# A fused attention kernel: preamble squares moved off GpSimd, denominators of the last batch summed from the probabilities, another queue order there

### What does this kernel compute?

```python
def attn(x):                       # L0_attn
    x = rmsnorm(x) * norm_w
    q, kv = x @ Wq, x @ Wkv        # 16 query heads, 8 key heads, 8 value heads
    q, k = l2norm(q) * (q_gamma + 1) * 8, l2norm(k) * (k_gamma + 1) * 8
    sim = tanh(q @ k.T / 50) * 50 * 64 ** -0.5
    sim = where(causal, -max, sim)
    return (softmax(sim) @ v) @ Wout

x = x + layernorm(attn(layernorm(x)))
x = x + layernorm(real(ifft(fft(layernorm(x)) @ w)) + bias)
```

### What does the change do?

The squares of pairs 1 and 3 of batch 0 go from GpSimd to ScalarE, and the centring of batch 1's tokens from GpSimd to VectorE. The sum of the squares of pairs 2 and 3 is issued inside batch 0, after the first scores, behind the transpose of batch 1's tokens. In the last batch VectorE makes no partial sums; TensorE sums every masked probability block for the denominators instead (10 blocks for each unit and head in place of 4). In that batch the norms' store and their first spread come after the denominators of the batch before on the DMA queue.

```diff
--- before.py
+++ after.py
@@ -49,7 +49,7 @@
     uses = [("xT", 0)]
     for i in range(PAIRS):
         uses += [("pj", 0, i, k) for k in range(3)] + [("first_ssq",)] * (i == 1) + [("ssq", 0, 0)] * (i == 2)
-    uses += [("v", 0, t) for t in range(T)] + [("ssq", 0, 1), ("xT", 1)]
+    uses += [("v", 0, t) for t in range(T)] + [("xT", 1), ("ssq", 0, 1)]
     for b in range(B):
         nb, prep = b + 1, b <= B - 2
         for i in range(PAIRS):
@@ -293,10 +293,11 @@
                 if post:
                     store_den(p, 2)
                     spread_den(p, 2)
-                store_norms(b, 1)
-                if post:
-                    spread_landed(p, 2)
-                spread_norms(b, 2)
+                if prep:
+                    store_norms(b, 1)
+                    if post:
+                        spread_landed(p, 2)
+                    spread_norms(b, 2)
                 if post:
                     load_residual(p)
                 if b <= B - 4:
@@ -305,6 +306,9 @@
                     store_den(p, 3)
                     spread_den(p, 3)
                     spread_landed(p, 3)
+                if not prep:
+                    store_norms(b, 1)
+                    spread_norms(b, 2)
                 spread_norms(b, 3)
                 store_den(b, 0)
                 spread_den(b, 0)
@@ -442,6 +446,23 @@
                                            stop=(t == T - 1))
                 mm.then_inc(written(*use)[0], 1)
 
+            def last_denominators(i):
+
+
+                q = UN * (B - 1) + G * i
+                use = ("den", B - 1, i)
+                wait(pe, mask_done, 4 * (q + G))
+                wait(pe, *vacant(*use))
+                for t in range(T):
+                    for j in range(t + 1):
+                        for g in range(G):
+                            for h in range(2):
+                                at = P_AT[j][h] + (t - j) * P
+                                rows = slice((2 * h + g) * TILE_C, (2 * h + g + 1) * TILE_C)
+                                mm = pe.matmul(bank_of(*use)[rows, 0:P], pick[:, t, :],
+                                               prob[(q + g) % P_BUFS][:, at:at + P], start=(t == 0), stop=(t == j == T - 1))
+                mm.then_inc(written(*use)[0], 1)
+
             def out_project(p):
                 pe.wait_ge(wo_ready, 1)
                 wait(pe, o_done, PAIRS * (p + 1))
@@ -541,6 +562,10 @@
 
 
                 p, nb = b - 1, b + 1
+                if b == 0 and i == 0:
+                    for k in range(2):
+                        pe.wait_ge(first_sq[k], 2)
+                    sum_squares(("ssq", 0, 1), (0, 1))
                 if prep:
                     project(nb, i)
                 if i == 0:
@@ -587,7 +612,7 @@
                     if prep:
                         values_of_pair(b, i, post)
                     elif i >= 1:
-                        denominators(b, i - 1)
+                        last_denominators(i - 1)
                     else:
                         denominators(p, PAIRS - 1)
                     scores(b, i, 1, 1)
@@ -617,16 +642,13 @@
             sum_squares(("ssq", 0, 0), (1,))
             project(0, 3)
             project_values(0, range(T))
-            for i in range(2):
-                pe.wait_ge(first_sq[i], 2)
-            sum_squares(("ssq", 0, 1), (0, 1))
             token_transpose(1)
             batches(iteration)
             x1_transpose(B - 2)
             mixing(B - 2)
             last_warm(LAST_WARM)
             values(B - 1, UN - 2)
-            denominators(B - 1, PAIRS - 1)
+            last_denominators(PAIRS - 1)
             values(B - 1, UN - 1)
             for g in range(G):
                 last_fan(g)
@@ -745,10 +767,21 @@
                     tanh(b, G * i + 1, 2)
 
             token_copy(0)
-            for i in range(PAIRS):
-                p_copy(0, i, range(3))
+            def first_squares(i):
+                for k in (1, 2):
+                    wait(act, *copied("pj", 0, i, k))
+                if i == 3:
+                    wait(act, *written("ssq", 0, 0))
+                act.activation(sq[1][:], raw[i][:], ACT.Square).then_inc(first_sq[1], 1)
+
+            p_copy(0, 0, range(3))
+            p_copy(0, 1, range(3))
+            first_squares(1)
+            p_copy(0, 2, range(3))
+            p_copy(0, 3, range(3))
             v_copy(0, range(T))
             token_copy(1)
+            first_squares(3)
             batches(iteration)
             exp(B - 1, UN - 1)
             x1_copy(B - 2)
@@ -845,18 +878,8 @@
                     if post and prep and i == 2:
                         rstd(1, p, EPS_LN)
 
-            def first_squares(i):
-                for k in (1, 2):
-                    wait(gp, *copied("pj", 0, i, k))
-                if i == 3:
-                    wait(gp, *written("ssq", 0, 0))
-                gp.tensor_tensor(sq[1][:], raw[i][:], raw[i][:], ALU.mult).then_inc(first_sq[1], 1)
-
             rstd(0, 0, EPS_RMS_LN)
-            first_squares(1)
             rstd(0, 1, EPS_RMS_LN)
-            center_tokens(1)
-            first_squares(3)
             batches(iteration)
             mask(B - 1, UN - 1)
             rstd(3, B - 2, EPS_LN)
@@ -867,10 +890,10 @@
 
         @block.vector
         def _(ve):
-            def center_first():
-                wait(ve, rs_done[0], 1)
-                for t in range(T):
-                    ve.tensor_scalar(xin[0][:, t, :], xin[0][:, t, :], ln[0][1][:, t, 0:1], ln[0][3][:, t:t + 1],
+            def center_first(m):
+                wait(ve, rs_done[0], m + 1)
+                for t in range(T):
+                    ve.tensor_scalar(xin[m][:, t, :], xin[m][:, t, :], ln[0][1][:, t, 0:1], ln[0][3][:, t:t + 1],
                                      ALU.subtract, ALU.mult).then_inc(x_centered, 1)
 
             def setup_weights():
@@ -1026,17 +1049,15 @@
                                    .rearrange("p t (h o) -> p t h o", o=1).broadcast_to([P, T, 2, DH]))\
                       .then_inc(fan_done, 1)
 
-            def weigh(b, i, groups=range(G)):
+            def weigh(b, i):
 
                 n = PAIRS * b + i
                 last = n == PAIRS * B - 1
                 wait(ve, o_done, n)
-                for g in groups:
+                for g in range(G):
                     wait(ve, av_done, G * n + g + 1)
                     wait(ve, *((last_spread, g + 1) if last else (spread_done[g], 32 * (n + 1))))
                     ve.tensor_tensor(og[g][:], acc[:, g, :], spread[:, g, :], ALU.mult).then_inc(og_done, 1)
-                if G - 1 not in groups:
-                    return
                 wait(ve, og_done, G * (n + 1))
                 if i == 0 and b >= 1:
                     wait(ve, *written("op", b - 1))
@@ -1125,7 +1146,8 @@
                         elif post:
                             weigh(p, i + 2)
                     if i >= 1:
-                        sums(b, G * i - 1)
+                        if prep:
+                            sums(b, G * i - 1)
                     elif post:
                         sums(p, UN - 1)
                     if not prep:
@@ -1151,7 +1173,8 @@
                             invert(p, PAIRS - 1)
                     if i == 0 and not prep:
                         inverse_norms(2 * b + 2, "ssq", b, 1)
-                    sums(b, G * i)
+                    if prep:
+                        sums(b, G * i)
                     if prep and i % 2 == 1:
                         floor_squares("ssq", nb, i // 2)
                     if i == 0:
@@ -1171,7 +1194,7 @@
                             second_residual(b - 2)
 
             token_stats(0)
-            center_first()
+            center_first(0)
             setup_weights()
             setup_gains()
             first_squares(0)
@@ -1180,14 +1203,13 @@
             inverse_norms(0, "first_ssq")
             token_stats(1)
             floor_squares("ssq", 0, 0)
+            center_first(1)
             inverse_norms(1, "ssq", 0, 0)
             first_squares(2)
             normalize(0, 0)
             floor_squares("ssq", 0, 1)
             batches(iteration)
-            weigh(B - 1, PAIRS - 2, (0,))
-            sums(B - 1, UN - 1)
-            weigh(B - 1, PAIRS - 2, (1,))
+            weigh(B - 1, PAIRS - 2)
             invert(B - 1, PAIRS - 1)
             mix_out(B - 2)
             y_stats(B - 2)
```

### Where does the old version spend its time?

The page is one execution under the profiler, slowest core; times in us unless marked ns, Lnnn a source line. Parts: engine busy times, 40 slices in busy tenths (PEclk is TensorE's granted clock), DMA queues, the critical chain, the costliest instruction groups (busy, mean ns, idle before and its releaser), DMA issues.

```text
span 578.9 us, 12053 instructions
## 1 busy us (share of the span) xinstructions
PE 541.7 (94%) x4555; PEld 299.7 (52%) x4555; DVE 438.5 (76%) x1017; ACT 432.0 (75%) x448; POOL 198.6 (34%) x383
## 2 busy tenths in 40 slices
PE   6788999999999999999999999999999999949993
PEld 4343555456454655456455645455454655526462
DVE  4786657886786778768986778859885788839976
ACT  2359888887889788987888788986988877853820
POOL 2514422261422533343323524243222314321433
PEclk9899999999999999999999999999999999979997
DMA  5225133433435143533526233433425323143111
GB/s 168 57 67 129 46 97 96 117 97 81 96 102 133 46 96 105 116 92 96 115 78 151 47 91 92 116 95 97 102 61 134 78 75 105 37 118 96 65 55 37
DMA packets 36471, 53.28 MB, mean 92 GB/s; under 512 B 4277, under 2 KB 23998, under 8 KB 36414
## 3 DMA queue, kind: packets, MB, share of 16 engines
q1 hardware_dynamic: 36414, 52.52, 36.0%
HBM read 47.26 MB, written 5.24 MB: 91 GB/s over the span
## 4 chain that ended last, share of the span: by engine, by line
PE 56%; DVE 18%; ACT 7%; issue 6%; DMA 3%; POOL 2%; SPq 1%; POOLq 0%; DVEq 0%; ACTq 0%
PE acc L420 24%; PE score L402 13%; PE bank L363 5%; PE bank L451 4%; PE bank L441 4%; ACT prob L697 3%; PE bank L371 3%; ACT prob L703 2%; DVE p_sum L1007 2%; DVE ln L935 2%; DVE p_sum L1010 2%; DVE xres L1055 2%; DVE og L1037 2%; PE bank L379 1%; DVE ysq L978 1%
## 5 line engine op out<-in xcount | busy, mean ns | idle before, releaser
L821 POOL TENSOR_SCALAR_AFFINE_SELECT prob<-prob 128x256 f32<-128x256 f32 x256 | 121.1, 506 | 276.0 <-ACT prob L703 276.0
L697 ACT ACTIVATE prob<-score 128x768 f32<-128x768 f32 (+1 forms) x192 | 163.0, 882 | 62.6 <-PE score L402 61.7
L402 PE MATMUL score<-raw 64*128 64x512 f32 (+3 forms) x1024 | 166.0, 453 | 2.6 <-ACT prob L697 2.6
L420 PE MATMUL acc<-prob,vs 128*64 128x512 f32 (+3 forms) x1024 | 146.5, 439 | 8.6 <-DVE og L1037 8.1
L703 ACT ACTIVATE prob<-prob 128x2560 f32<-128x2560 f32 x64 | 150.0, 2344 | 1.0
L420 PEld LDWEIGHTS acc<-prob,vs 128*64 128x64 f32 x1024 | 68.8, 138 | 100.7 <-issue 63.9
L402 PEld LDWEIGHTS score<-raw 64*128 64x128 f32 x1024 | 86.6, 188 | 48.5 <-issue 32.0
L363 PE MATMUL bank<-xT,w_c 128*128 128x512 f32 x192 | 98.0, 632 | 4.7 <-DVE ssg L954 2.9
L1018 DVE RECIPROCAL rden<-bank 128x128 f32<-128x128 f32 x32 | 30.6, 956 | 63.6 <-PE bank L441 63.6
L652 ACT COPY raw<-bank 128x512 f32<-128x512 f32 x96 | 56.1, 585 | 23.7 <-PE bank L363 23.6
L1037 DVE TENSOR_TENSOR og<-acc,spread 128x512 f32<-128x512 f32 x64 | 42.3, 685 | 36.0 <-DMA spread<-den_rows 34.5
(11 more groups left out here) (115 smaller groups left out, 468.2 us busy)
## 6 DMA issues: line engine op xcount, KB each, us to landing
scale<-rn_rows SPq DMA_DIRECT2D x64, 384.0 KB, 5.1
spread<-den_rows SPq DMA_DIRECT2D x124, 128.0 KB, 3.2
xin<-in_L_attn_tokens_dram SPq DMA_DIRECT2D x8, 256.0 KB, 5.5
xres<-in_L_attn_tokens_dram SPq DMA_DIRECT2D x8, 256.0 KB, 5.4
den_rows<-rden SPq DMA_DIRECT2D x31, 64.0 KB, 1.5
out_dram<-res SPq DMA_DIRECT2D x7, 256.0 KB, 5.3
rn_rows<-rn SPq DMA_DIRECT2D x17, 64.0 KB
prob<-in_L_attn_Wkv_dram SPq DMA_DIRECT2D x2, 256.0 KB, 3.9
```

The costliest lines, as they stand in the source:

```text
L402: mm = pe.matmul(s[:, h, at:at + N - j * P], kq[rows, 0, j * P:(j + 1) * P], kq[rows, 1 + g, j * P:N], start=True, stop=True)
L420: mm = pe.matmul(acc[h * DH:(h + 1) * DH, g, j * P:N], vs[j][b % V_BUFS][:, head * DH:(head + 1) * DH], prob[q % P_BUFS][:, P_AT[j][h]:P_A ...
L697: act.activation(prob[q % P_BUFS][:, at:at + 2 * w].rearrange("p (g n) -> p g n", g=2), score[(UNITS * k + u) % 2][:, :, 0:w], ACT.Tanh).t ...
L821: gp.affine_select(out=blk, in_=blk, compare_op=ALU.is_ge, fill=0.0, base=0, pattern=[[0, 2], [1, P]], channel_multiplier=-1).then_inc(mas ...
```

### How long did it take before?

| | before |
|---|---|
| median of 3 runs | 583.01 us (581.13 to 584.76) |
| profiled execution, its own time | 580.59 us |
| its span | 578.9 us |
| PE busy | 541.7 us, 94% |
| VectorE (DVE) busy | 438.5 us, 75% |
| ScalarE (ACT) busy | 432.0 us, 75% |
| GpSimd (POOL) busy | 198.6 us, 34% |
| PE busy in the 36th of 40 slices (14.5 us each) | 4 tenths, granted clock 7 tenths of full |
| chain that ended last | PE 56%, DVE 18%, ACT 7%, issue 6%, DMA 3% |

### Faster or slower?

Faster: a run takes 1.0% less time than it did.

The changed kernel took 578.53 us in the median of 7 runs (575.08 to 579.15), the kernel before in the same sessions 584.76 us (7 runs, 581.13 to 585.31). The ratio is 0.990, with a 95% interval of 0.9867 to 0.9933: 1.0% or about 5.8 us faster, where 576.9 us was forecast. The profiled execution took 578.79 us, its span is 577.1 us. That is near the median of its kernel, while the profiled execution of the kernel before (580.59 us) was quicker than all seven of its timed runs, so the two profiles lie only 1.8 us apart.

The account below looks back on a forecast made before the run. The prediction took TensorE, busy 94% of the span, to bound the kernel. From 583.0 us it took 2.4 for the preamble and 3.7 for the last batch (8.5 + 1.3 - 6.1): 576.9 us, range 573.5 to 580.5.

Parts of the forecast that it names:

- Preamble: Norm chain ahead of the first scores: 4.4 us of held VectorE steps go, less costs; 2 to 3 us gained, likeliest 2.4.
- Queue order: Last batch: with the previous batch's last denominators sent first, TensorE's 4.6 us wait for the weighing should nearly vanish.
- TensorE has 9 us of products to fill that time: Last batch: the norms land some 3 us later, but 9 us of TensorE products cover this.
- 3 us for the delay: Last batch: the norms, queued after the denominators, land some 3 us later.
- Sums on TensorE: Last batch: 4.3 us wait for partial sums nearly vanishes, against 1.5 us more for each of four sums, 6.1 us.
- The clock: Last batch: the slow clock of the stretch with the waits should mostly go, an estimated 1.3 us gained.
- the total of the last batch: Last batch: 8.5 us of waits plus 1.3 of clock minus 6.1 of extra matmuls, net 3.7 us gained.
- 8.5 us of waits: Last batch: TensorE's waits for the partial sums (4.3 us) and for the weighing (4.6 us), both nearly vanishing.
- The way to the other side: Last batch: late norms hold the next scores as long as the products waited; 6.1 us extra against 2.4 gained, 586.7 us.

### Why was the prediction right in its total, and the steps that it had wrong?

The kernel is 1.0% (5.8 us) faster, forecast 6.1 us. The main cause is the queue order in the last batch, worth 1.1% (6.4 us) wherever it was measured; the preamble is worth 0.5% (2.7 us); summing on TensorE in the last batch costs 0.6% (3.3 us) and takes half of the queue order's gain back. What pays in the last batch is that the last denominators of the batch before no longer stand behind the norms and the residual on the queue: their store took 1.53 us instead of 4.91, and the products of pair 0 no longer wait 4.6 us. The runs, as ratios to the kernel before, all with the new preamble:

| last batch | sums on VectorE | sums on TensorE |
|---|---|---|
| old queue order | 0.9953 (0.9933 to 0.9972) | 1.0010 (0.9991 to 1.0029) |
| new queue order | 0.9844 (0.9812 to 0.9877) | 0.9900 (0.9867 to 0.9933), the change |

The two effects add: 1.1% down each column, 0.6% across each row.

**Preamble, 2.4 us forecast, 2.7 measured (1.6 to 3.9).** The forecast said that GpSimd's two squares hold VectorE's norm chain up by 4.4 us, that centring on VectorE costs 0.9 us, and that the sum of squares, moved behind the first scores, pays some back. It holds. In the kernel before, the two VectorE steps beside GpSimd's squares took 2.26 and 2.72 us. In the changed kernel the two steps took 0.23 and 0.29 us, and the centring 1.12 us. With the squares alone put back on GpSimd, steps of 2.26 and 2.72 us came back, the first scores came 22.1 us after the first square instead of 17.6, and the kernel took 0.7% (4.3 us) more than with them on ScalarE. So the squares alone are worth about the 4.4 us that they were priced at, and by the difference of the ratios the other two moves cost some 1.6 us, within wide intervals; no run took these two apart. The Trainium skill, page "SBUF — State Buffer", section "Who interferes with whom", says that VectorE and GpSimd share a pair of ports, that an instruction of VectorE with two SBUF inputs, or in a two-port mode, contends for it, and that the loser is blocked rather than slowed; the trace agrees, as the held instructions ended 0.07 to 0.15 us after GpSimd's, while one that read its input from PSUM took its usual 0.29 us beside the same square.

**Queue order: the mechanism was right.** The forecast said that the last denominators of the batch before had been ready for ten microseconds while norms and a load of the residual stood ahead of them on the queue. Sent first, their store went at 499.77 us instead of 510.73 and took 1.53 us instead of 4.91, and TensorE's wait of 4.6 us for the weighing is gone. With only the old order put back, TensorE waited 9.15 us there, and the kernel took 583.69 us.

**The failed step: "TensorE has 9 us of products to fill that time".** The norms of pair 2 now land later, and the forecast let 9 us of products cover that. Its 3 us for the delay was right: counted from VectorE's reciprocal of the denominators at about 489 us, which opens the stretch, they landed after 25.6 us in the kernel before (514.90 - 489.29) and after 28.8 us in the changed one (517.20 - 488.38). The cover was not there. The products of a pair, both units, take 4.53 us; 9 us is twice that, as if the row with x32 held one unit, but it holds both (a single unit has a row with x16, 2.38 us). So TensorE waited 4.38 us for the norms of pair 2, a wait that was priced at nothing. How long the spread of these norms takes is part of it: 7.02 us in the changed kernel's profile, but 6.33 and 5.2 us in two other kernels with the same queue order. With the spread of pair 3 held back until that of pair 2 had landed, it took 5.11 us, the wait was 1.45 us, and the kernel took 575.55 us; as 5.2 us also occurred without holding back, the cause of the 7.02 us stays open.

**Sums on TensorE: booked at a net cost of 1.8 us, they cost 3.3.** The forecast counted the 4.3 us that TensorE waited for VectorE's partial sums as saved, against 6.1 us of work. Nearly all of that saving was not there, in either order. In the old order it turned into a longer wait for the weighing (3.3 and 4.8 us in the kernel with the new preamble alone, 9.15 us with the sums on TensorE as well). In the new order it turned into the wait for the norms: with VectorE's sums back, TensorE waited 3.69 us for them and then not for the norms, and the scores of pair 2 began 31.1 us after the reciprocal, against 30.3 us. What stayed is the work. It was forecast at 1.5 us for each of four sums, 6.1 us; by the records it is 2.32 against 1.05 us, 5.1 us in all. The first of the four falls into time in which TensorE would have waited anyway; the other three are 3.8 us, and the runs show 3.3 us net.

**The clock, 1.3 us forecast to come back.** In the kernel before, the products after TensorE's idle time ran at a granted clock of 0.76 and took 5.93 us. In the changed kernel's profile the same products ran at full clock in 4.53 us, but the scores after the new wait ran at 0.55, close to the 1.2 GHz level, and took 3.12 instead of 1.77 us. So in these profiles the 1.40 us came back and 1.35 us were lost again behind the new wait. They are not lost in every execution: the kernel with the two squares back on GpSimd, whose last batch is the same, had 3.09 us of wait and full clock after it. From the reciprocal of the denominators that opens the stretch to the last fan-out (the matmuls that spread the last reciprocals) it took 67.6 us there and 70.5 us in the changed kernel's profile; it was 71.9 us in the kernel before, 75.5 us with the old order and the sums on TensorE, and 66.5 us with the new order and the sums on VectorE.

That the total of the last batch came out near (3.7 us forecast, 3.1 measured) is in part luck. Sorted by what the runs can tell apart, the forecast gave the queue order 5.5 us (4.2 of the 8.5 us of waits, and the clock's 1.3) where it measured 6.4, and the sums on TensorE -1.8 us where they measured -3.3; the two errors go opposite ways. The way to the other side that the forecast named, scores waiting for the late norms as long as the products had waited, did come true in the changed kernel's profile (4.38 us against 4.64). Its price of 586.7 us was far too high, because it let this one wait eat up the saving of both old waits and the clock; the kernel took 578.53 us.

Left open: how often the executions of the changed kernel have the slow scores; what makes the spread of the norms take from 5.2 to 7.02 us with the same queue order; whether the spreads apart give 0.3% at all, as the intervals overlap; and what centring on VectorE and the later sum of squares are worth each. The spreads apart together with the sums on VectorE was not tried.

### What carries over to other kernels?

When a wait is removed, follow the engine to its next wait before booking the gain: two waits in series, where the second ends at a time that something else sets (here a DMA queue), are one wait, and moving work onto the bounding engine to end the first of them only adds the work. Check what stands ahead of a transfer whose data are ready on a shared queue; here that order alone was worth 1.1%, more than either computational change. Before a stretch of work is used as cover, read how many units its row holds.

### What did the runs show of the hardware?

- A GpSimd fp32 product of 128x1536 elements (2.75 us) held a VectorE instruction that started during it and read SBUF until it ended, be it a `tensor_scalar` of 128x128 (2.26 instead of 0.23 us) or a product (2.72 instead of 0.29 us). A `tensor_scalar` of 128x128 that read PSUM was not held (0.29 us, started 0.24 us into the GpSimd product).
- A spread of the norms is two broadcasts of 384 KB, to partitions 0 to 63 and 64 to 127. The second landed 5.11 us after its issue with nothing behind it on the queue, and after 5.2, 6.33 and 7.02 us in three kernels with the next two behind it; the later two of these took 6.6 to 8.0 us. The Trainium skill, page "SBUF — State Buffer", section "Can I just issue two DMAs to hit both halves?", says that all transfers of a kernel land by default on the same 16 engines and that two at once gained only 6% over one; the trace agrees in direction, as four broadcasts issued together took 6.6 to 8.0 us for the last two, where the last two issued apart took 3.96 and 5.12 us.
- A store of 64 KB took 1.53 us on an empty queue and 4.91 us behind the norms' spread and a load.
- TensorE's granted clock in the work behind an idle time was 0.55 behind 4.38 us, but full behind 3.09 and 1.45 us in the executions profiled. It was 0.50 in the scores that followed an idle time of 3.66 us and 2 us of sums in the kernel before.
- 80 matmul records of 128x32 with four row blocks of the output in turn took 2.32 us, 29 ns each; 32 took 1.05 us, 33 ns each.
